# Layer-norm factors of the last panel on VectorE, and its four row blocks shared between ScalarE and VectorE

**Profiler page.** The page is one execution under the profiler, slowest core; times in us unless marked ns, Lnnn a source line. Parts: engine busy times, 40 slices in busy tenths (PEclk is TensorE's granted clock), DMA queues, the critical chain, the costliest instruction groups (busy, mean ns, idle before and its releaser), DMA issues.

```text
span 1005.3 us, 11532 instructions
## 1 busy us (share of the span) xinstructions
PE 937.2 (93%) x3521; PEld 638.2 (63%) x3521; DVE 746.4 (74%) x974; ACT 570.4 (57%) x630; POOL 291.2 (29%) x353
## 2 busy tenths in 40 slices
PE   7899999999995889899999689999999999999995
PEld 2355565565563665566666367787878787878783
DVE  3598988989987563577777579777777787777760
ACT  6687898797793452466666353434343434344442
POOL 1125325325324130456666660110111011101011
PEclk9999999999997898999999889999999999999998
DMA  9995767767710484899998999999797979797800
GB/s 315 364 365 184 258 211 235 231 222 229 231 52 3 132 288 144 289 318 361 353 365 270 220 208 210 209 222 202 156 193 155 192 155 191 156 197 151 163 1 21
DMA packets 233062, 211.62 MB, mean 211 GB/s; under 512 B 7384, under 2 KB 171244, under 8 KB 233020
## 3 DMA queue, kind: packets, MB, share of 16 engines
q1 hardware_dynamic: 224048, 205.55, 77.3%
q10 hardware_dynamic: 8492, 4.21, 1.6%
q0 software_dynamic: 480, 1.38, 0.4%
HBM read 206.91 MB, written 4.19 MB: 210 GB/s over the span
## 4 chain that ended last, share of the span: by engine, by line
PE 66%; DVE 12%; POOL 9%; issue 5%; ACT 4%; DMA 2%; SPq 2%; DVEq 0%; ACTq 0%; POOLq 0%
PE ps L620 15%; PE ps L1256 11%; PE ps L1250 11%; PE ps L1251 11%; PE ps L1280 4%; DVE ml L1151 3%; PE ps L597 3%; PE ps L1203 3%; DMA ring<-in_adj_dram 2%; DVE acc L856 2%; POOL ln L711 1%; DVE bnst L753 1%; PE ps L1287 1%; PE ps L1194 1%; POOL ln L709 1%
## 5 line engine op out<-in xcount | busy, mean ns | idle before, releaser
L620 PE MATMUL ps<-ring,xs 128*128 128x512 f32 x512 | 230.0, 602 | 11.7 <-DMA ring<-in_adj_dram 11.7
L1347 ACT ACTIVATE mh<-ring 128x2048 fp32r<-128x2048 f32 x64 | 122.5, 1914 | 200.4 <-PE ps L1256 195.5
L1432 DVE TENSOR_TENSOR ml<-ring,mh 128x2048 fp32r<-128x2048 f32 x64 | 148.3, 2318 | 85.5 <-ACT mh L1347 85.5
L620 PEld LDWEIGHTS ps<-ring,xs 128*128 128x128 f32 x512 | 97.0, 193 | 125.4 <-issue 110.9
L1151 DVE TENSOR_TENSOR ml<-ring,mh 128x1024 fp32r<-128x1024 f32 x96 | 121.3, 1310 | 54.9 <-ACT mh L1027 53.9
L1425 DVE STREAM_TRANSPOSE ring<-ring 128x2048 f32<-128x2048 f32 x64 | 147.6, 2307 | 14.7 <-DMA ring<-in_adj_dram 7.5
L708 POOL TENSOR_TENSOR ln<-mv,lnc 128x4 f32<-128x4 f32 x32 | 30.1, 940 | 362.9 <-DVE mv L757 362.9
L680 ACT ACTIVATE junk_a<-ring,nbig 128x2048 int8<-128x2048 f32 x64 | 128.0, 2000 | 9.0 <-DMA ring<-in_adj_dram 4.6
L1027 ACT ACTIVATE mh<-ring 128x1024 fp32r<-128x1024 f32 x96 | 98.4, 1055 | 34.9 <-PE ps L1194 27.4
L1250 PE MATMUL ps<-mh,x1h 128*128 128x512 f32 x256 | 111.4, 435 | 6.3 <-DVE x1l L1330 6.3
L856 DVE TENSOR_TENSOR acc<-acc,ring 128x2048 f32<-128x2048 f32 x48 | 113.4, 2362 | 3.3 <-DMA ring<-in_adj_dram 2.3
(11 more groups left out here) (169 smaller groups left out, 1369.5 us busy)
## 6 DMA issues: line engine op xcount, KB each, us to landing
ring<-in_adj_dram SPq DMA_DIRECT2D x119, 1024.0 KB, 6.4
ring<-in_adj_dram SPq DMA_DIRECT2D x260, 256.0 KB, 5.3
xp<-in_x_dram SPq DMA_DIRECT2D x16, 256.0 KB, 6.9
xs<-in_x_dram SPq DMA_DIRECT2D x8, 256.0 KB, 9.1
x_rows<-z ACTq DMA_DIRECT2D x8, 256.0 KB, 6.3
self<-in_L_gnn_x_dram SPq DMA_DIRECT2D x16, 128.0 KB, 4.1
ring<-x_rows SPq DMA_DIRECT2D x8, 256.0 KB, 6.3
xp<-x_rows SPq DMA_DIRECT2D x8, 256.0 KB, 6.1
```

The costliest lines, as they stand in the source:

```text
L620: last = pe.matmul(ps[:, par, :], xs[:, k, :], ring[:, q, b * PANEL:(b + 1) * PANEL], start=(k == 0), stop=False, skip_group_check=True)
L1347: act.activation(pieces(mh, q), turned_slot(q), ACT.Copy).then_inc(hi3, 1)
L1432: dve.tensor_tensor(pieces(ml, q), turned_slot(q), pieces(mh, q).bitcast(FP32), ALU.subtract).then_inc(lo3, 1)
```

**Starting point.**

- time, median of 3: 1006.78 us (1006.23 to 1007.07)
- profiled execution, its own time: 1007.42 us
- its span in the trace: 1005.3 us
- busy: TensorE matmul: 937.2 us (93%)
- busy: VectorE: 746.4 us (74%)
- busy: ScalarE: 570.4 us (57%)
- busy: GpSimd: 291.2 us (29%)
- mean granted clock of TensorE: 0.973

**Task.**

```python
def _layernorm(x, axis=-1, eps=1e-05):
    m = jnp.mean(x, axis=axis, keepdims=True)
    v = jnp.var(x, axis=axis, keepdims=True)
    return (x - m) / jnp.sqrt(v + eps)

# x: 4096 x 128, adj: 4096 x 4096
x = _layernorm(x + _L0_gnn_ref(x, adj, ...), axis=-1)

def _cxin_conv(x, a, eps, W, b):
    ax = a @ x
    h = ax + (1.0 + eps[0]) * ax
    for i in range(3):
        h = jax.nn.relu(h @ W[i].T + b[i])
    return h
out1 = _cxin_conv(x1, G1, eps1, W1, b1)      # x1 = x, G1 = adj
out2 = _cxin_conv(x2, G2, eps2, W2, b2)      # G2 = adj
merged = jnp.concatenate((out1, out2), axis=1)
x = _layernorm(x + merged @ Wm.T + bm, axis=-1)
```

**Patch.** For the last panel of the third pass alone, GpSimd no longer computes the factors (mean and variance to scale and bias). VectorE does, right behind its own statistics, with another formula: an integer seed for the reciprocal square root and three Newton steps in place of a power and one Newton step. Then ScalarE normalises row blocks 0 and 1 and VectorE row blocks 2 and 3; ScalarE issues the store once both are done.

```diff
+        def dve_factors(dve, steps, out_sem, moments, f):
+
+            v, hv, t, y, nm = f[:, 0, :], f[:, 1, :], f[:, 2, :], f[:, 3, :], f[:, 4, :]
+            steps.did(dve.tensor_scalar(v, moments[:, :, 1], LN_EPS, None, ALU.add))
+            steps.settle()
+            steps.did(dve.tensor_scalar(y.bitcast(I32), v.bitcast(I32), -0.5, RSQRT_SEED, ALU.mult, ALU.add))
+            steps.did(dve.tensor_scalar(hv, v, -0.5, None, ALU.mult))
+            steps.settle()
+            for _ in range(3):
+                steps.did(dve.tensor_tensor(t, y, y, ALU.mult))
+                steps.settle()
+                steps.did(dve.tensor_tensor(t, t, hv, ALU.mult))
+                steps.settle()
+                steps.did(dve.scalar_tensor_tensor(y, t, 1.5, y, ALU.add, ALU.mult))
+                steps.settle()
+            dve.scalar_tensor_tensor(nm, moments[:, :, 0], -1.0, y, ALU.mult, ALU.mult).then_inc(out_sem, 1)
...
@@ pool_pass3, post
-                pool.wait_ge(stats3, r + 1)
-                layer_norm_factors(pool, steps, factors3, mv, ln)
+                if not (isinstance(r, int) and r == PANELS - 1):
+                    pool.wait_ge(stats3, r + 1)
+                    layer_norm_factors(pool, steps, factors3, mv, ln)
...
@@ act_pass3, norm
-                for b in range(BLK):
+                own = 2 if isinstance(r, int) and r == PANELS - 1 else BLK
+                for b in range(own):
                     last = act.activation(z[:, b, D:2 * D], z[:, b, 0:D], ACT.Identity, scale=ln[:, 3, b:b + 1],
                                           bias=ln[:, 4, b:b + 1])
                 last.then_inc(normed3, 1)
-                act.wait_ge(normed3, r + 1)
+                act.wait_ge(normed3, r + (1 if own == BLK else 2))
                 act.dma_start(blocks3(out_rows, r), z[:, :, D:2 * D]).then_inc(stored, 16)
...
@@ dve_pass3
             add(PANELS - 1)
+            dve.wait_ge(stats3, PANELS)
+            dve_factors(dve, steps, factors3, mv, ln)
+            dve.wait_ge(factors3, PANELS)
+            dve.wait_ge(stored, PANELS * 16)
+            for b in (2, 3):
+                last = dve.tensor_scalar(z[:, b, D:2 * D], z[:, b, 0:D], ln[:, 3, b:b + 1], ln[:, 4, b:b + 1],
+                                         ALU.mult, ALU.add)
+            last.then_inc(normed3, 1)
```

**Estimate beforehand.** The prediction took the tail after TensorE's last merge matmul, where nothing overlaps, to set the end. Gains of 0.59 us (factors) and 0.82 us (normalisation) sum to 1.41 us: 1006.78 - 1.41 = 1005.4 us, range 1004.5 to 1006.4 us.

**Outcome.** About level: a run takes 0.2% less time than it did.

| | before | after |
|---|---|---|
| time, median | 1007.21 us (1005.46 to 1011.02) | 1005.39 us (1003.81 to 1008.70) |
| span of the profiled execution | 1005.3 us | 1003.4 us |
| busy: VectorE | 746.4 us | 751.0 us |
| busy: GpSimd | 291.2 us | 289.0 us |

The ratio of the times is 0.998 with a 95% interval of 0.9971 to 0.9988. So the kernel became faster by about 1.8 us, and the interval holds gains from 1.2 to 2.9 us. The median of before is 1007.21 us here, from 22 runs and not from the three shown above. Of the 4.6 us more that VectorE is busy, the new operations are 2.8 us; the other 1.8 us lie in the low parts that it computes in pass 3 (148.3 us before, 150.1 us after), whose code did not change.

A forecast was written before the change was run, and what follows sets the result against it.

The forecast's parts named there:

- the start of the sum: The time before the change, 1006.78 us, from which the prediction subtracted its gain of 1.41 us.
- That the tail sets the end: After TensorE's last merge matmul nothing overlaps, so every duration there is on the path; the 990 us before are untouched.
- The factors: Last panel's tail: twelve dependent VectorE steps, 2.64 us, replace the handoff and GpSimd factors, 3.23 us; gain 0.59 us.
- The normalisation: Last panel's tail: ScalarE normalises two blocks, about 0.83 us, not four, 1.65 us; VectorE's two take about 0.5; gain 0.82 us.
- The sum: Both gains in the tail together: 1.41 us, or 0.14%, giving 1005.4 us.
- the passes ahead of the tail: Everything before the tail, 990 us, was claimed to stay untouched.
- The way to a slower kernel: VectorE's issue stalls 3.9 us in the tail's new straight-line code, ending at 1009.3 us; chance of slower 0.04.

**Why the prediction was right.**

The change shortens a tail in which one operation waits for the next, and the time follows that tail. From the end of VectorE's last aggregation to the issue of the store, the kernel takes 3.40 us in place of 4.90 us. This is 1.50 us of the 1.8 us between the medians, and it lies within what the times allow, 1.2 to 2.9 us. About half of it comes from the factors on VectorE and half from sharing the row blocks.

The time itself, 1005.4 us predicted and 1005.39 us measured, agrees more closely than the working does, and that is luck: the start of the sum, 1006.78 us, was 0.43 us under the 1007.21 us of more runs, and the predicted gain of 1.41 us was 0.41 us under the 1.82 us between the medians.

**That the tail sets the end.** The prediction took every duration behind the last merge as fully on the path, and said that the rest stays as it is. With twelve Newton steps in place of three, 27 more operations of VectorE, the tail in the trace was 5.3 us longer than with three, and 3.83 us or 0.38% longer than before; the time was 0.37% over before (interval 0.25% to 0.50%). This step held.

**The factors, 3.23 us down to 2.64 us as predicted.** They took 2.49 us, so the gain was 0.74 us and not 0.59. The term was 0.15 us too dear. It used a distance of 0.21 us between dependent operations, read behind one single reciprocal; in the Newton chain the distance is 0.197 us (998.01, 998.21, and so on), which is 0.14 us less over eleven distances. With the factors on VectorE alone, the way from the last aggregation to the store was 0.75 us shorter than before. The times can't tell so little apart: that kernel's was 1.0003 times that of before (0.9991 to 1.0016).

**Whether the engine or the formula makes this gain.** The engine does, with this formula. Twelve dependent steps on GpSimd, without its 1.02 us power and with stand-in values, took 3.51 us; on VectorE 2.49 us. GpSimd's dependent operations start 0.277 us apart and last 0.20 us, in that run as in the kernel before; VectorE's start 0.197 us apart and last 0.16 us. Eleven such distances are 0.88 us of the 1.02 us between the engines; the rest is the independent operation and the start and end of the chain. GpSimd's own shorter formula, eight dependent steps of which one is the power, took 3.23 us. The shorter formula on VectorE was not tried, so what the formula is worth there is open.

**The normalisation, a gain of 0.82 us as predicted.** With ScalarE and VectorE each normalising two blocks the gain was 0.76 us, and 0.77 us where only the blocks were shared and GpSimd still computed the factors. ScalarE's two blocks took 0.88 us and not half of 1.65 us. From both numbers, each further block costs (1.65 - 0.88) / 2 = 0.385 us, and the first 0.495 us. The Trainium skill, page "ScalarE: Activation LUTs", section "What ACT_TABLE_LOAD costs", gives an activation with a bias pointer as 280 ns + 0.833 ns per element, 93 ns more for each further pointer, and 93 ns of overlap from one to the next. For 128 elements with scale and bias pointers that is an estimate of 0.48 us for the first and 0.39 us for each further one; this trace agrees. VectorE's two blocks took 0.60 us, not the 0.5 us forecast, and were still done 0.28 us before ScalarE's.

**The sum.** The two parts add up: 0.75 us alone and 0.77 us alone, 1.50 us together. The prediction had 1.41 us: the factors' gain 0.15 us too small and the normalisation's 0.06 us too large, which partly cancel.

**What the measured 1.8 us hold beyond that.** The prediction gave the passes ahead of the tail no share. In the profiled runs the last product ended 0.40 us earlier than before, with the same instructions up to there. The two traces differ long before that: VectorE's first operation behind the flag at the end of pass 1 starts at 322.23 us before and at 320.96 us after. With the factors on VectorE it ended at 986.65 us (whole change), 987.12 us (twelve Newton steps) and 987.81 us (ScalarE normalising all four blocks); with the factors on GpSimd and the blocks shared at 986.38 us, with the twelve steps on GpSimd at 986.83 us; before at 987.05 us. A kernel with the new code is thus both earlier and later than before. One kernel alone spreads more than that: 22 executions of the changed kernel span 1001.8 to 1006.8 us. Their twelve shortest spans (up to 1003.4 us) have a mean granted clock of TensorE of 0.975 to 0.977 of full speed, their ten longest (from 1003.8 us) one of 0.971 to 0.974; that the clock is the cause is not shown. An effect of the change on the passes of a few tenths of a microsecond is not ruled out by six traces, but none of them asks for it.

**The way to a slower kernel** was a stall of VectorE's issue, 3.9 us, in code that it runs for the first time. It did not come: the first new operation started 0.04 us after the last aggregation. But its price was misread. The prediction took it from two copies of an instruction, as a stall ahead of code that runs for the first time; the copy at 51.98 us started 0.03 us behind the operation before it, and the whole idle time lies ahead of the other, between passes 1 and 2 of the kernel before:

```profile
318.21 0.16 DVE L1536 TENSOR_SCALAR flag_i<-ps 128x1 int32<-128x1 f32 x1 [0.68 <-PE ps L1515]
319.54 2.00 ACT L1027 ACTIVATE mh<-ring 128x1024 fp32r<-128x1024 f32 x2 [4.86 <-issue]
322.23 0.17 DVE L771 TENSOR_SCALAR ed<-cs_all 128x4 f32<-128x4 f32 x1 [3.86 <-issue]
...
322.76 0.77 PE L1189 MATMUL ps<-mh,vh 128*128 128x512 f32 x1 [4.59 <-issue]
```

VectorE has just written a flag there. By the code, each engine then waits for the flag, loads it and branches on it, and ScalarE (4.86 us) and TensorE (4.59 us) sit idle at the same place. The new tail code has no such load or branch. How much of the 3.9 us is the flag and how much the code behind the branch is open.

**What to carry to other kernels.**

In a tail where nothing overlaps, count dependent steps and multiply by the distance from start to start on the engine at hand: twelve steps on VectorE, 0.197 us apart, took 2.49 us, and eight on GpSimd, 0.277 us apart with one of 1.02 us among them, 3.23 us. Splitting the last independent pieces over two engines was a second, additive gain; here both engines waited for the same signal. A gain of 1.5 us in 1007 us is smaller than the spread of single runs (1003.8 to 1008.7 us for the changed kernel), so judge it by distances in the trace from a common event, and ask of the times only that they don't contradict. Before an idle time becomes the price of a rival, look in the timeline at what stands around it.

**What the runs showed of the hardware.**

A small VectorE operation that needs no wait starts much earlier than one that has to wait for the operation before it: behind the seed (997.54) the independent hv started after 0.08 us (997.62), while the dependent steps start 0.197 us apart. Pass 1 of the kernel before shows the same, 0.08 us without a wait and 0.20 us with one:

```profile
129.43 0.16 DVE L785 TENSOR_TENSOR ed<-ed 128x4 f32<-128x4 f32 x1
129.63 0.16 DVE L787 TENSOR_TENSOR ed<-ed 128x4 f32<-128x4 f32 x1
129.71 0.15 DVE L788 TENSOR_TENSOR ed<-ed 128x4 f32<-128x4 f32 x1
```

The Trainium skill, page "VectorE: DVE Perf Modes", section "The DRAIN you can't avoid", says of eight copies that a semaphore after each costs nothing extra; for these 128x4 operations the trace differs: a wait costs about 0.12 us. So where a chain of tiny operations sets the end, two of them that are independent should stand side by side, with no wait between them.

GpSimd's power on 128x4 took 1.02 us, five times its multiplication (0.20 us), in the tail of the kernel before and in that of the kernel where only the blocks were shared. The 0.20 us hold for the tail: over all 32 uses in the kernel before, GpSimd's first operation of the factors (L708) took 0.19 to 2.15 us, in the median 1.09 us.
